# A perceiver layer with its attention prologue reordered, small shifts inside the attention loop, and TensorE kept multiplying between the steps of the expert routing

## What was changed

There are three parts. The prologue loads `x` first, has TensorE multiply ones with ones 34 times while it waits, makes `q` before values and keys, and splits `q` group by group; GpSimd issues all copies of the stacked `q`. The first values are made inside the first group of scores. In the loop the values start one score step earlier, the keys too, and ScalarE copies the values before the second exponential of a step and not behind it; the last weighted product goes to bank 7. In the routing TensorE runs 8, 7 and 5 float32 matmuls of the identity with a 128x512 tile of `x` into bank 7, which nothing reads.

```diff
# the order of the loads (SyncE)
+ x, ident, craw[0], wk_raw, wq, cols, wv_raw, craw[1]
- craw[0], wv_raw, wk_raw, x, ident, cols, wq, craw[1]
# TensorE, prologue
-                    pe.wait_ge(w_low, 1)
-                    product(0, 0, "v", 0, 0, 9)
-                    pe.wait_ge(w_low, 2)
-                    product(0, 0, "k", 0, 0, 9)
-                    product(0, 0, "v", 1, 0, 9)
-                    product(0, 0, "k", 1, 0, 9)
-                    pe.wait_ge(small_in, 32)
+                    pe.wait_ge(consts, 2)
+                    for _ in range(WARM):          # WARM = 34
+                        pe.matmul(bank(ps, 5, P), s.ones[:, :], s.ones[:, :], start=True, stop=True)
+                    pe.wait_ge(ident_in, 16)
                     s.ln.tensor_turn(pe, 0, xn)
...
                         last.then_inc(q_done, 1)
+                        if g == 0:
+                            pe.wait_ge(cl_done, NK)
+                            pe.wait_ge(w_low, 1)
+                            product(0, 0, "k", 0, 0, 9)
+                    product(0, 0, "k", 1, 0, 9)
-                    pe.wait_ge(q_copied, 2 * G - 1)
+                    pe.wait_ge(q_copied, 3)
                     pe.wait_ge(q_stacked_first, 16 * 2 * HG)
+                    def first_products(q):
+                        for kind, g, lo, hi in ((), (("v", 0, 0, 5),), (("v", 0, 5, 9),), (("v", 1, 0, 5),),
+                                                (("v", 1, 5, 9),), (("v", 2, 0, 4),), (("v", 2, 4, 9),),
+                                                (("k", 2, 0, 9),))[q]:
+                            if kind == "v" and g + lo == 0:
+                                pe.wait_ge(w_low, 2)
+                            product(0, 0, kind, g, lo, hi)
# GpSimd, prologue
+                    stack_q(pool, 0, 1, q_stacked_first)
+                    stack_q(pool, 1, 1, q_stacked_second)
+                    stack_q(pool, 2, 2, q_stacked_pool)
# the loop
-                                v_cuts = (0, 0, 0, 5, 9, 9, 9, 9, 9)
-                                k_cuts = (0, 0, 0, 0, 0, 0, 3, 6, 9)
+                                v_cuts = (0, 0, 4, 9, 9, 9, 9, 9, 9)
+                                k_cuts = (0, 0, 0, 0, 0, 3, 5, 7, 9)
...
                                 exps(b, i, 0)
-                                exps(b, i, 1)
                                 if c == 1:
                                     ... keep_v ...
+                                exps(b, i, 1)
# the end of the loop
-                    pe.wait_ge(o_kept, NB * G - 1)
+                    pe.wait_ge(kl_kept, NB * G)
                     for c in range(CB):
                         pe.wait_ge(eb_done, NB * U - CB + c + 1)
-                        weighted(1, G - 1, c)
+                        weighted(1, G - 1, c, 7)
# VectorE, prologue: the split of wv goes behind the four groups of q and the keys of group 1
+                    keep_kl(0, 1)
+                    dve.wait_ge(w_high, 2)
+                    dve.tensor_tensor(wv[1][:, :, :], wv_raw, wv[0][:, :, :].bitcast(F32), ALU.subtract)\
+                       .then_inc(w_low, 1)
# the routing (TensorE)
+        def stay_awake(pe, n):
+            for _ in range(n):
+                pe.matmul(bank(ps, 7), s.ident[:, :], x[:, 0, :], start=True, stop=True)
...
+                    stay_awake(pe, 8)
                     s.ln.tensor_turn(pe, 2, xn)
...
                     last.then_inc(lg_made, 1)
+                    stay_awake(pe, 7)
...
                               stop=True).then_inc(rank_made, 1)
+                    stay_awake(pe, 5)
                     pe.wait_ge(chosen_done, NT)
```

More of the change, by code:

```diff
@@ L28 @@
 RING = 8
+WARM = 34
 SP = 3
@@ L130, in cross_attention @@
             khl = sb(ctx, "k_split", [P, 2, KB], F32R)
+            early = sb(ctx, "early", [P, 2])
             vb = sb(ctx, "v", [P, CB, G, P])
@@ L145, in cross_attention @@
             names = ("x_in", "ctx0_in", "wv_in", "wk_in", "wq_in_q_out", "small_in", "consts", "w_high", "w_low",
-                     "q_done", "q_copied", "q_split", "q_stacked_pool", "q_stacked_first")
+                     "q_done", "q_copied", "q_split", "q_stacked_pool", "q_stacked_first",
+                     "q_stacked_second", "ident_in")
             (x_in, ctx0_in, wv_in, wk_in, wq_in_q_out, small_in, consts, w_high, w_low,
-             q_done, q_copied, q_split, q_stacked_pool, q_stacked_first) = \
+             q_done, q_copied, q_split, q_stacked_pool, q_stacked_first, q_stacked_second, ident_in) = \
                 [sem(ctx, n) for n in names]
@@ L161, in cross_attention @@
             oacc_at = s.oacc_at
-            qh, ql = [[at(f"{n}{i}", [P, 2, T], place + j * size // 2, F32R) for i, place in enumerate((pr_at, oacc_at))]
+            qh, ql = [[at(f"{n}{i}", [P, 2, T], place + j * size // 2, F32R) for i, place in enumerate((pr_at + 4 * size, oacc_at))]
                       for j, n in enumerate(("qh", "ql"))]
@@ L174, in v_bank @@
                 def v_bank(m):
-                    return bank(ps, 6 if isinstance(m, int) and m < 2 else 7)
+                    return bank(ps, 6 if isinstance(m, int) and m in (0, 2) else 7)
                 def v_place(par, c, g):
@@ L186, in ctx_low, with stack, stack_q @@
                                        ALU.subtract).then_inc(cl_done, 1)
-                def stack_q(eng, g, halves, done):
-                    eng.wait_ge(q_split, g + 2)
-                    for j in range(HG):
-                        for half in halves:
-                            src = (qh, ql)[half][g // 2][D * j:D * j + D, :, :].bitcast(F32)
-                            eng.dma_start(qs[64 * half:64 * half + 64, j, g:g + 2, :].bitcast(F32)
+                def stack(eng, b, g):
+                    m = b * G + g
+                    eng.wait_ge(kl_kept, m + 1)
+                    if not (isinstance(m, int) and m < 2):
+                        eng.wait_ge(sb_ready, m * CB - CB)
+                    for j in range(HG):
+                        for half in range(2):
+                            eng.dma_start(ks[64 * half:64 * half + 64, g % 2, j, :].bitcast(F32),
+                                          k_halves(m)[D * j:D * j + D, :, :].bitcast(F32)).then_inc(k_stacked[g], 16)
+                def stack_q(eng, g, n, done):
+                    eng.wait_ge(q_split, g + n)
+                    for j in range(HG):
+                        for half in range(2):
+                            src = (qh, ql)[half][g // 2][D * j:D * j + D, g % 2:g % 2 + n, :].bitcast(F32)
+                            eng.dma_start(qs[64 * half:64 * half + 64, j, g:g + n, :].bitcast(F32)
                                           .rearrange("p g t -> p (g t)"),
-                                          src.rearrange("p g t -> p (g t)").unsqueeze(1).broadcast_to([D, 2, 2 * T]))\
+                                          src.rearrange("p g t -> p (g t)").unsqueeze(1).broadcast_to([D, 2, n * T]))\
                                .then_inc(done, 16)
@@ L200, in _ @@
                 def _(sp):
[L201 to L212, removed]
                     def load(b, par):
@@ L220, in _ @@
                     rows = "(k p) n -> p k n"
+                    sp.dma_start(x, d["x"].rearrange("(t p) c -> p t c", p=P)).then_inc(x_in, 16)
+                    sp.dma_start(s.ident[:, :], d["ident"]).then_inc(ident_in, 16)
                     sp.dma_start(craw[0], ctxT[:, :, 0:KB]).then_inc(ctx0_in, 16)
+                    sp.dma_start(wk_raw, d["Wk"].rearrange(rows, p=P)).then_inc(wk_in, 16)
+                    sp.dma_start(wq, d["Wq"].rearrange(rows, p=P)).then_inc(wq_in_q_out, 16)
+                    sp.dma_start(s.cols[:, :], d["cols"]).then_inc(small_in, 16)
                     sp.dma_start(wv_raw, d["Wv"].rearrange(rows, p=P)).then_inc(wv_in, 16)
[L223 to L227, removed]
                     sp.dma_start(craw[1], ctxT[:, :, KB:2 * KB]).then_inc(ctx_loaded, 16)
-                    stack(0, 0)
-                    stack(0, 1)
-                    stack_q(sp, 0, (0, 1), q_stacked_first)
+                    stack(sp, 0, 0)
+                    stack(sp, 0, 1)
                     sp.wait_ge(q_split, G)
@@ L238, in blocks @@
                             b = it * 2 + par
-                            stack(b, 2)
-                            stack(b, 3)
+                            stack(sp, b, 2)
+                            stack(sp, b, 3)
                             if not last:
@@ L243, in blocks @@
                             if not (last and par == 1):
-                                stack(b + 1, 0)
-                                stack(b + 1, 1)
+                                stack(sp, b + 1, 0)
+                                stack(sp, b + 1, 1)
                     blocks(0)
@@ L256, in _ @@
                     pool.memset(s.eps[:, :], EPS).then_inc(consts, 1)
-                    pool.memset(s.ones[:, :], 1.0)
```

(69 more changed lines are left out.)

## The program it belongs to

```python
x = x + cross_attention(layernorm(x), ctx, Wq, bq, Wk, bk, Wv, bv, Wo, bo)   # 16 heads of 32, 8192 keys
x = x + self_attention(layernorm(x), Wq, Wk, Wv, Wo)                         # causal, ALiBi slopes, 512 keys
# feed-forward: softmax over 8 experts, top 2, the higher-numbered chosen expert is the one that counts
scores = softmax(layernorm(x) @ gate_w + gate_b); dispatch = weights of the top 2
for i in range(8):
    wi = dispatch[:, i:i+1]
    y = relu(xf * wi @ w1[i] + b1[i]) @ w2[i] + b2[i]
    out = where(wi > 0, y, out)
x = x + out
```

## Baseline

| what | us |
|---|---|
| time, median of 3 (lowest to highest) | 1201.88 (1199.6 to 1202.46) |
| the profiled execution: its own time / its span | 1199.75 / 1198.1 |
| TensorE busy (matmul), share of the span | 1110.0, 93% |
| VectorE busy, share | 956.0, 80% |
| ScalarE busy, share | 802.2, 67% |
| mean granted TensorE clock | 0.971 of full |
| first context block landed (ScalarE starts on it) | 6.07 |
| VectorE: 4 moments of `x` / 4 normalise operations, each in sum | 2.46 / 1.92 |
| VectorE: high-low split of `wv` (128x1536) | 2.50 |
| TensorE: 16 transposes of the prologue / of the routing | 1.91 / 3.67 |

### Profiler output for the unedited kernel

The page is one execution under the profiler, slowest core; times in us unless marked ns, Lnnn a source line. Parts: engine busy times, 40 slices in busy tenths (PEclk is TensorE's granted clock), DMA queues, the critical chain, the costliest instruction groups (busy, mean ns, idle before and its releaser), DMA issues. The chain is left out here.

```text
span 1198.1 us, 17376 instructions
## 1 busy us (share of the span) xinstructions
PE 1110.0 (93%) x6005; PEld 726.1 (61%) x6005; DVE 956.0 (80%) x701; ACT 802.2 (67%) x923; POOL 241.0 (20%) x189
## 2 busy tenths in 40 slices
PE   5699999999999999999999999987799649999997
PEld 3365656565656565656565666632575548888885
DVE  3388888989888889888898888896514568888886
ACT  4277777777768687777686877662446227777775
POOL 2101201102012011020120120002630114544454
PEclk9799999999999999999999999999799869999999
DMA  7852534343535444434344343316580369999991
GB/s 228 188 138 73 129 100 104 100 106 96 131 71 130 101 100 105 116 88 120 84 117 114 87 119 84 98 44 222 104 178 18 141 262 382 363 370 339 360 358 61
DMA packets 73018, 183.58 MB, mean 153 GB/s; under 512 B 13868, under 2 KB 14892, under 8 KB 64191
## 3 DMA queue, kind: packets, MB, share of 16 engines
q1 hardware_dynamic: 68400, 170.16, 47.9%
q0 software_dynamic: 4576, 12.91, 4.2%
HBM read 101.07 MB, written 5.41 MB: 89 GB/s over the span
## 5 line engine op out<-in xcount | busy, mean ns | idle before, releaser
L549 DVE TENSOR_TENSOR den_acc<-den_acc,probs 128x2048 f32<-128x2048 f32 x220 | 511.1, 2323 | 87.7 <-ACT probs L427 80.3
L427 ACT ACTIVATE probs<-psum 128x1024 f32<-128x1024 f32 x448 | 428.4, 1051 | 208.3 <-PE psum L322 205.4
L322 PE MATMUL psum<-wide,k_stack 128*128 128x512 f32 x1024 | 296.4, 401 | 12.4 <-issue 10.6
L322 PEld LDWEIGHTS psum<-wide,k_stack 128*128 128x128 f32 x1024 | 187.5, 189 | 106.6 <-issue 63.4
L185 POOL TENSOR_TENSOR ctx_l<-ctx_raw,ctx_h 128x512 fp32r<-128x512 f32 x48 | 94.1, 1976 | 606.1 <-ACT ctx_h L431 606.1
L329 PE MATMUL psum<-probs,v 128*32 128x512 f32 x1792 | 207.0, 599 | 4.0 <-DVE o_acc L507 4.0
L1704 DVE TENSOR_TENSOR wsplit_l<-w,wsplit_h 128x2048 fp32r<-128x2048 f32 x68 | 154.1, 2285 | 4.2 <-ACT wsplit_h L1700 3.8
L1700 ACT CAST wsplit_h<-w 128x2048 fp32r<-128x2048 f32 x68 | 129.7, 1910 | 15.7 <-PE psum L2036 15.7
L329 PEld LDWEIGHTS psum<-probs,v 128*32 128x32 f32 x1792 | 51.8, 110 | 123.4 <-issue 118.1
L300 PE MATMUL psum<-wv_h,ctx_h 128*128 128x512 f32 x192 | 76.3, 397 | 12.8 <-DVE wv_l L511 12.1
L303 PE MATMUL psum<-ctx_h,wk_h 128*128 128x512 f32 x192 | 81.6, 425 | 4.7 <-ACT v L406 1.9
(11 more groups left out here) (243 smaller groups left out, 1429.7 us busy)
## 6 DMA issues: line engine op xcount, KB each, us to landing
w<-in_w SPq DMA_DIRECT2D x68, 1024.0 KB, 7.1
k_stack<-k_split SPq DMA_DIRECT2D x504, 128.0 KB, 2.7
ctx_raw<-in_ctxT SPq DMA_DIRECT2D x16, 768.0 KB, 4.8
q_stack_s<-qh_s SPq DMA_DIRECT2D x8, 256.0 KB, 5.8
k_stack_s<-khl_s POOLq DMA_DIRECT2D x8, 256.0 KB, 7.2
x_in<-in_x SPq DMA_DIRECT2D x1, 1024.0 KB, 10.4
wq<-in_Wq SPq DMA_DIRECT2D x1, 1024.0 KB, 11.0
k_stack<-k_split_second SPq DMA_DIRECT2D x8, 128.0 KB, 2.7
```

The lines of the kernel that those rows point to most:

```text
L322: last = pe.matmul(sbank(2 * (q % SP) + j), ks[:, g % 2, 2 * pair + j, c * P:c * P + P], qs[:, 2 * pair + j, g, :], start=True, stop=True)
L427: act.activation(pr[i % RING][:, 2 * pair:2 * pair + 2, :], ps[:, at * 1024:at * 1024 + 1024], ACT.Exp).then_inc((ea_done, eb_done)[pair], 1)
L549: dve.tensor_tensor(dacc[:, g, :, :], dacc[:, g, :, :], pr[i % RING][:, :, :], ALU.add).then_inc(den_added, 1)
```

## Timing with the edit

New time over old: 0.9885, so faster.

The changed kernel took 1187.25 us (median of 4 runs, 1183.51 to 1192.23) where the kernel before took 1201.8 us. The ratio is 0.9885, with a 95% interval of 0.9842 to 0.9927: faster by 14.5 us, where 32 us were forecast, and just outside the range of 1157 to 1187.

A forecast was written before the change was run, and what follows sets the result against it. TensorE was taken to bound the attention loop, and chains of waits through VectorE and the DMAs the prologue and routing. 1201.9 - 12 - 17 - 4 + 1 = about 1170 us, 1157 to 1187 in 8 of 10 cases.

The forecast's parts named there:

- The prologue, forecast minus 12: Before the loop: x first, first scores at about 34.5 us, second group at about 49 instead of 61.29: minus 12 us.
- The loop, forecast minus 17: Attention loop: copying v between two exponentials removes about 0.3 us a group lost before keys; some 60 groups: minus 17 us.
- The rival, VectorE falling behind by a later second exponential: Attention loop: every group grows by 0.6 us, plus 38, giving about 1223 us; slower at all had chance 0.03.
- The end of the loop, forecast minus 4: Loop's end: the last weighted product no longer waits 3.95 us for VectorE: minus 4 us.
- The routing, forecast plus 1: Routing: eight multiplications take about 8.5 us, transposes start 2 to 5 us late, gather gives back about 2.5: plus 1 us.

The follow-up runs named there:

- a second series: The changed kernel run again with no edit, beside the kernel before: 1190.14 us against 1202.17, ratio 0.9882.

## Looking back

### Why the prediction was wrong

The change made the kernel 14.5 us faster (1187.25 against 1201.8 us; 12.0 us in a second series), and 32 us were forecast. **The main cause of the gain is the new order inside the attention loop with its new end.** With these alone in the kernel before, it took 1182.5 us instead of 1201.4, that is 18.9 us less. **The main cause of the shortfall is the prologue**, which gained about 2 us in the mean instead of 12. Two more costs came on top: 32 bytes of placement cost 6 us of the loop, and the first eight multiplications in the routing 3.3 to 5.8 us.

- **The prologue, forecast minus 12: the step that failed.** It said that the first group's q would be stacked while TensorE was still at the later products, and put nothing for a wait for the stacked keys, so that scores start at 34.5 us. The load of `x`, the normalising and the start of `q` came as forecast, but the first scores started at 43.6 us. TensorE had ended the second keys at about 35.7, and waited 7.9 us for the stacked keys. GpSimd's queue moves q at the same time: a copy of 128 KB of keys landed in a median of 2.7 us in the kernel before, and in 6.3 us here. With the q of the second and later groups held back until the first keys had landed, the scores started at 37.2 us at full clock, and this wait was gone. That didn't help the kernel (1192.9 us), since the second group then waited 9.8 us for its own keys, until 61.9 us. The Trainium skill says in "DMA: Bandwidth & Descriptors", section "Queues, rings and completion order", that each DMA engine takes turns between the queues that have work for it. The trace agrees in that the keys wait longer beside the other queue: 18.7 us from their first issue to the scores beside the later q copies, and at most 10.6 without.
- **The prologue varies from run to run.** Behind the wait the granted clock is half until about 49.6 us, so the four score matmuls took 2.05 us instead of 1.09; the old prologue had this cost too, behind its own wait. Over the five traces with the new prologue unchanged, the first scores started between 42.1 and 48.1 us, and the first weighted product between 64.2 and 70.6 (69.9 and 70.0 with the old prologue). Its gain is 2 us in the mean, and next to none in two of them; this is a likely reason why the changed kernel's times lie further apart than those of before.
- **The loop, forecast minus 17: right in its mechanism, and cut by a cost that was not foreseen.** The step was that keys no longer wait for the copy of the values, 0.3 us in each of 60 groups. With the loop's part alone a group fell from 11.88 to 11.62 us, 15 us in all, and 0.24 of these 0.26 us are the shorter way from the scores to the keys. In the whole change it fell only to 11.72, 9.4 us. The new prologue brings an 8-byte tile that moves the values, the context and the probabilities up by 32 bytes, and in this kernel the value matmuls then came every 232.8 ns in the mean instead of 226.7. With nothing but this tile put elsewhere, the pace was 227.8 ns, the group at 11.62 us, and the kernel at 1182.0 us. The forecast had no term for the tile.
- **The rival, VectorE falling behind by a later second exponential: did not happen.** The group became shorter, and VectorE was busy for 181 of 200 us of the loop at 11.62 us a group. The 1223 us given for it are 2 us off by the forecast's own terms: without the loop's gain of 17, and with 38 more, they add up to 1225.
- **The end of the loop, forecast minus 4: right, and undersized.** The wait of 3.95 us is gone, and the last product, which ran at a clock of 0.66 behind that wait, is about 1.5 us shorter as well.
- **The routing, forecast plus 1: wrong by the start and by the clock of the eight multiplications.** The step was that TensorE could begin them 1.6 to 4.6 us ahead of the normalised `x`, and that a faster gather gives most of the delay back. In the changed kernel's first trace it began them at the same moment (931.8 and 932.3 us), so all their 9.6 us but the first 1.1 lay on the path; in the three other traces that have them it began 1.4 to 1.9 us ahead, and they took 8.6 to 9.8 us, where 8.5 were forecast. The transposes were only 1.8 us shorter for it. From normalising to the experts it took 38.4 us in that trace and 36.4 to 38.8 in the others, against 33.1 before and 33.1 to 34.4 in the traces without the eight. The gather got 1.4 to 1.8 us shorter where it ran at full clock, not 2.5, and in one of the four traces with all the multiplications it ran at a clock of 0.57 all the same and took 5.5 us. Without the eight (and with the small tile moved) the kernel took 1179.8 us, 2.2 us less than with the tile moved alone; by the ratios to the kernel before it is 5 us, and the two intervals touch.
- **The experts, not in the forecast:** plus 1.6 us in the profiled execution, whose first expert began at a clock of 0.58 (217.0 us from the start of the experts to the end, 215.4 before). A second profiled execution of the changed kernel had 217.0 as well, the five traces of its parts and variants 215.4 to 215.6. Why is open; the medians are too far apart to show it.

What stays open: which of the shifted tiles slows the matmuls, and by what. That the 32 bytes do it is shown; why is not. The matmuls that slowed are those that read the context halves. The loop's edits were not tried one by one either.

### What to carry to other kernels

Before an engine is kept busy to hold its clock, look at when it can begin and when its input is there: filler that starts together with the input holds back the work behind it by its full length. Copies that an earlier start sets free land on the same DMA engines as those they used to precede, so price them together and not one by one. Before trusting one trace of a stretch that follows a pause, take a second one: here the clock behind the same pause differed from run to run. When a change adds a tile, however small, in the middle of the memory, put it behind the hot tiles or compare the mean time of an untouched matmul group before and after.

### What the hardware showed that was not expected

- A shift of tiles by 32 bytes changed the pace of the matmuls that make the values by 2.2% (from 227.8 to 232.8 ns for 128x512, in the same order of the loop and at the same granted clock of 1.00), and cost 6 us of 1187. All four traces with the higher place have 232.8 ns, all four with the lower 226.7 to 227.8.
- Between the transposes' end and `q`, TensorE stood still for 3.3 us in the changed kernel, and the granted clock in the 12 us around it was 0.86; in other runs of the same prologue it was 1.00 (after a pause of 3.6 us) or 0.72 (after 3.5 us in one of them). The first quarter of `q` took 5.1 us instead of the 3.5 that each of the others took. So a pause of that length was followed by a lower clock in some runs and not in others.
- In the prologue 128 KB copies of keys landed in a median of 2.7 us with no q copies beside them, and in 6.3 us (11.1 at most) with GpSimd's.
